# One level of Strassen's algorithm for the base product of a routed feed-forward kernel

## The diff under test

The square part of x times C (x: 1024 by 512, C: 512 by 512) is cut into 2 by 2 blocks, x into blocks of 512 tokens by 256, C into 256 by 256. Winograd's form of Strassen's algorithm is used: seven products of half size (P1 to P7) in place of eight, of the blocks and of the sums S1 to S4 of blocks of x and T1 to T4 of blocks of C. GpSimd makes the S sums in eight instructions of 512 columns each, after the x tiles have landed; VectorE makes the T sums from a float32 copy of C that ScalarE writes. Both are split into hi and lo again. The products' results are combined partly by accumulating in PSUM, partly by copies that ScalarE keeps and VectorE adds. The hi/lo split of C's blocks changes from 384 and 264 columns to 256 and 392, and leaves out the block of C that only occurs in sums (right half of rows 0 and 1). The diagonals of the first three blocks are added before their splits. The tiles' last steps are done in the order 0 to 7. The core of the diff:

```diff
-HALF_A = 3 * P
+HALF = D // 2
+HALF_A = HALF
...
+            return a[:, :, :].rearrange(flat3)[:, 0:4 * D * 2].rearrange("p (s g k t) -> p s g k t", s=4, g=2, k=2)
+        s_f, sx_hi, sx_lo = as_s(wm_f), as_s(wm_hi), as_s(wm_lo)
...
+        kept = c_f[:, :, :].rearrange(flat3).rearrange("p (n t c) -> p n t c", n=2, t=4)
+        p1_kept, p6_kept = kept[:, 0], kept[:, 1]
+        p7_kept = t_f[:, :, :, :].rearrange(flat4)[:, 0:4 * HALF].rearrange("p (t c) -> p t c", t=4)
...
+        z_banks = (0, 1)
+        S1, S2, S4, S3 = range(4)
+        T2, T1, T3, T4 = range(4)
+        T_READY = {T3: 1, T1: 2, T2: 3, T4: 4}
...
+            def x_block(i, j):
+                return x_f[:, 2 * i:2 * i + 2, 2 * j:2 * j + 2, :]
+            pool.wait_ge(m_lo_done, pieces_to(KC - 1))
+            pool.wait_ge(s_lo_done, pieces_to(KC - 1))
+            for g in range(2, GROUPS):
+                pool.wait_ge(x_in[g], 16)
+            for g in range(2):
+                nc.gpsimd.tensor_tensor(s_f[:, S1, g], x_block(1, 0)[:, g], x_block(1, 1)[:, g],
+                                        ALU.add).then_inc(s_summed, 1)
+            for g in range(2):
+                pool.wait_ge(x_in[g], 16)
+            pool.wait_ge(s_summed, 2)
+            for g in range(2):
+                nc.gpsimd.tensor_tensor(s_f[:, S2, g], s_f[:, S1, g], x_block(0, 0)[:, g],
+                                        ALU.subtract).then_inc(s_summed, 1)
+            pool.wait_ge(s_summed, 4)
+            for g in range(2):
+                nc.gpsimd.tensor_tensor(s_f[:, S4, g], x_block(0, 1)[:, g], s_f[:, S2, g],
+                                        ALU.subtract).then_inc(s_summed, 1)
+            for g in range(2):
+                nc.gpsimd.tensor_tensor(s_f[:, S3, g], x_block(0, 0)[:, g], x_block(1, 0)[:, g],
+                                        ALU.subtract).then_inc(s_summed, 1)
...
+                    if b < KC:
+                        a = D if lo and b < 2 else lo
+                        nc.scalar.copy(c_f[:, b, lo:lo + HALF], ps[:, bank, 0:HALF]).then_inc(c_copied, 1)
+                        nc.scalar.copy(r_hi[:, b, a:hi], ps[:, bank, a - lo:hi - lo]).then_inc(c_hi_done, 1)
...
+            act.wait_ge(c_summed, BLOCKS)
+            s_high(S1)
+            narrow_out(0)
+            s_high(S2)
+            narrow_out(1)
+            t_high(T2)
+            t_high(T1)
+            narrow_out(2)
+            s_high(S4)
+            narrow_out(3)
+            s_high(S3)
+            narrow_out(4)
+            t_high(T3)
+            t_high(T4)
+            for t in range(5, TILES):
+                narrow_out(t)
...
+            nc.scalar.copy(sums[:, 0:STAY, 0:HALF],
+                           bias_all[:, 0:HALF].unsqueeze(1).to_broadcast([P, STAY, HALF])
...
+            def p1_out(t):
+                act.wait_ge(p1_summed, t + 1)
+                nc.scalar.copy(p1_kept[:, t], ps[:, wide_banks[t], 0:HALF]).then_inc(p1_copied, 1)
+            act.wait_ge(t_summed, 4)
+            p1_out(0)
+            exp(0)
+            for t in range(1, STAY):
+                p1_out(t)
+            for t in range(STAY):
+                act.wait_ge(p6_summed, t + 1)
+                nc.scalar.copy(p6_kept[:, t], ps[:, wide_banks[t], HALF:]).then_inc(p6_copied, 1)
...
+            for z in range(2):
+                act.wait_ge(p7_summed, z + 1)
+                nc.scalar.copy(p7_kept[:, 2 * z:2 * z + 2], ps[:, z_banks[z], :].rearrange("p (t c) -> p t c", t=2)
+                               ).then_inc(p7_copied, 1)
...
+            for b in range(EARLY):
+                c_diagonal(b)
+            for b in range(EARLY):
                 c_low(b)
+            c_diagonal(KC - 1)
+            c_low(KC - 1)
             for g in range(1, GROUPS):
                 x_low(g)
             c_low(KC)
...
+            dve.wait_ge(c_copied, 2 * KC)
+            b00, b01, b10, b11 = (c_f[:, 2 * i:2 * i + 2, l * HALF:(l + 1) * HALF] for i in range(2) for l in range(2))
+            nc.vector.tensor_tensor(t_f[:, T3], b11, b01, ALU.subtract).then_inc(t_summed, 1)
+            nc.vector.tensor_tensor(t_f[:, T1], b01, b00, ALU.subtract).then_inc(t_summed, 1)
+            dve.wait_ge(t_summed, 1)
+            nc.vector.tensor_tensor(t_f[:, T2], t_f[:, T3], b00, ALU.add).then_inc(t_summed, 1)
+            dve.wait_ge(t_summed, 3)
+            nc.vector.tensor_tensor(t_f[:, T4], b10, t_f[:, T2], ALU.subtract).then_inc(t_summed, 1)
...
+            def s_split_low(s):
+                dve.wait_ge(sx_hi_done, s + 1)
+                nc.vector.tensor_tensor(sx_lo[:, s], s_f[:, s], sx_hi[:, s].bitcast(F32),
+                                        ALU.subtract).then_inc(sx_lo_done, 1)
...
+            s_split_low(S1)
+            s_split_low(S2)
+            t_split_low(T2)
+            t_split_low(T1)
+            s_split_low(S4)
+            s_split_low(S3)
+            t_split_low(T3)
+            t_split_low(T4)
...
+            dve.wait_ge(s_summed, 8)
+            dve.wait_ge(p1_copied, STAY)
+            nc.vector.tensor_tensor(c01, p1_kept, bias_of(1), ALU.add).then_inc(sums_step, 1)
+            nc.vector.tensor_tensor(c10, p1_kept, bias_of(0), ALU.add).then_inc(sums_step, 1)
             hgt_low(0)
...
+            dve.wait_ge(sums_step, 2)
+            for t in range(STAY):
+                dve.wait_ge(p5_summed, t + 1)
+                nc.vector.tensor_tensor(c11[:, t], ps[:, wide_banks[t], HALF:], c01[:, t],
+                                        ALU.add).then_inc(p5_added, 1)
...
+            dve.wait_ge(p5_added, STAY)
+            for n in (2, 3):
+                late_out(n)
...
+            dve.wait_ge(p6_copied, STAY)
+            nc.vector.tensor_tensor(c10, c10, p6_kept, ALU.add).then_inc(sums_step, 1)
...
+            dve.wait_ge(p7_copied, 2)
+            nc.vector.tensor_tensor(c11, c11, p7_kept, ALU.add).then_inc(sums_step, 1)
             hgt_low(1)
+            dve.wait_ge(sums_step, 4)
+            for z in range(2):
+                dve.wait_ge(p4_summed, z + 1)
+                mine = c10[:, 2 * z:2 * z + 2]
+                nc.vector.tensor_tensor(mine, ps[:, z_banks[z], :].rearrange("p (t c) -> p t c", t=2), mine,
+                                        ALU.add).then_inc(p4_added, 1)
...
+            def product(dst, t, left, right, clears):
+                for c in range(2):
+                    for n, (low_x, low_r) in enumerate(passes):
+                        mm = nc.tensor.matmul(dst, left(low_x, t, c), right(low_r, c),
+                                              start=(clears and c == 0 and n == 0), stop=(c == 1 and n == 2),
+                                              skip_group_check=True)
+                return mm
+            def a_block(i, j):
+                return lambda low, t, c: x_part(x_lo if low else x_hi, i * STAY + t, 2 * j + c)
+            def s_block(s):
+                return lambda low, t, c: (sx_lo if low else sx_hi)[:, s, t // 2, c, t % 2 * P:t % 2 * P + P]
+            def b_block(j, l):
+                return lambda low, c: (r_lo if low else r_hi)[:, 2 * j + c, l * HALF:(l + 1) * HALF]
+            def t_block(n):
+                return lambda low, c: (t_lo if low else t_hi)[:, n, c, :]
...
+            def z_half(t):
+                return ps[:, z_banks[t // 2], t % 2 * HALF:t % 2 * HALF + HALF]
...
-                    pe.wait_ge(late_added, 2)
+                    pe.wait_ge(late_added, 4)
...
-            for t in range(STAY - 1):
-                base(t)
+            pe.wait_ge(c_lo_done, 2 * KC)
+            for t in range(STAY):
+                product(left_half(t), t, a_block(0, 0), b_block(0, 0), True).then_inc(p1_summed, 1)
+            for t in range(STAY):
+                pe.wait_ge(p1_copied, t + 1)
+                product(left_half(t), t, a_block(0, 1), b_block(1, 0), False)
+            pe.wait_ge(sx_lo_done, S2 + 1)
+            pe.wait_ge(t_lo_done, T2 + 1)
+            for t in range(STAY):
+                product(right_half(t), t, s_block(S2), t_block(T2), False).then_inc(p6_summed, 1)
             turn(0, 0)
             turn(0, 1)
-            base(STAY - 1)
+            pe.wait_ge(sx_lo_done, S1 + 1)
+            pe.wait_ge(t_lo_done, T1 + 1)
+            for t in range(STAY):
+                pe.wait_ge(p6_copied, t + 1)
+                product(right_half(t), t, s_block(S1), t_block(T1), False).then_inc(p5_summed, 1)
             pe.wait_ge(narrow_copied, TILES)
             pe.wait_ge(hgt_lo_done, 2)
...
+            pe.wait_ge(sx_lo_done, S4 + 1)
+            for t in range(STAY):
+                pe.wait_ge(p5_added, t + 1)
+                product(right_half(t), t, s_block(S4), b_block(1, 1), False)
+            pe.wait_ge(sx_lo_done, S3 + 1)
+            pe.wait_ge(t_lo_done, T3 + 1)
+            pe.wait_ge(late_added, 2)
+            for t in range(STAY):
+                mm = product(z_half(t), t, s_block(S3), t_block(T3), t % 2 == 0)
+                if t % 2:
```

(145 more changed lines are left out.)

39 lines of the change are left out of this document (26 added, 13 removed).

## What the kernel has to compute

```python
def _L0_cond_ref(x, language_ids, W, Wr, A, B):
    base = jnp.einsum('btd,od->bto', x, W)
    logits = jnp.einsum('btd,ed->bte', x, Wr) + bias[:, None, :]   # bias: 5.0 at the tile's language
    topw, topi = jax.lax.top_k(logits, 2)
    weights = jax.nn.softmax(topw, axis=-1)
    gates = jnp.sum(jax.nn.one_hot(topi, 8) * weights[..., None], axis=-2)
    h = jnp.einsum('btd,erd->bter', x, A)
    return base + 2.0 * jnp.einsum('bter,bte,eor->bto', h, gates, B)

def _L0_ffn_ref(x, W_base, b_base, W_router, lora_A, lora_B):
    ...
    base = x @ W_base.T + b_base          # h, w: as h and gates above, with lora_A, W_router
    return base + 2.0 * jnp.einsum('ter,eor,te->to', h, lora_B, w)

out = x + _L0_ffn_ref(_L0_cond_ref(x, itok, cond_W, cond_Wr, cond_A, cond_B), ffn_W_base, ...)
```

## Baseline

| | |
|---|---|
| median of 3 runs | 76.22 us (76.04 to 77.05) |
| the profiled execution, its span | 77.04 us, 75.2 us |
| TensorE matmul busy | 71.6 us, 95%, 436 instructions |
| VectorE busy | 42.9 us, 57%, 110 instructions |
| ScalarE busy | 20.3 us, 27%, 38 instructions |
| GpSimd busy | 0.9 us, 1%, 7 instructions |
| chain of waits that ended last | TensorE 95%, of it line 520: 46% |

### Its profile

How to read it: one execution, slowest core, us unless ns; L and a number is a source line. 1 busy time by engine, 2 the same in 40 slices (tenths; PEclk the granted TensorE clock), 3 DMA queues, 4 the chain that set the end, 5 groups by cost and what they waited for, 6 DMA issues and landing times.

```text
span 75.2 us, 1105 instructions
## 1 busy us (share of the span) xinstructions
PE 71.6 (95%) x436; PEld 65.9 (88%) x436; DVE 42.9 (57%) x110; ACT 20.3 (27%) x38; POOL 0.9 (1%) x7
## 2 busy tenths in 40 slices
PE   4999999999999999999999999999999999999960
PEld 4989999999999999999888888998888889888950
DVE  0089899965669920000689209979894005296470
ACT  1532258245399323222930022001000005000000
POOL 4000000000000000000000000000000000000000
PEclk9999999999999999999999999999999999999999
DMA  0999999980000000000000000000000000029565
GB/s 8 264 363 345 382 413 421 418 317 25 0 0 0 0 0 0 0 9 0 0 0 4 0 0 0 0 9 0 0 0 0 0 0 0 0 107 384 206 236 182
DMA packets 3604, 7.70 MB, mean 102 GB/s; under 512 B 528, under 2 KB 1296, under 8 KB 3600
## 3 DMA queue, kind: packets, MB, share of 16 engines
q1 hardware_dynamic: 3312, 7.31, 26.2%
q10 hardware_dynamic: 288, 0.33, 1.3%
HBM read 5.54 MB, written 2.10 MB: 102 GB/s over the span
## 4 chain that ended last, share of the span: by engine, by line
PE 95%; DVE 1%; issue 0%
PE ps L520 46%; PE ps L461 26%; PE ps L559 17%; PE ps L450 4%; PE ps L554 2%; DVE x_f L443 1%; DVE zeros L269 0%
## 5 line engine op out<-in xcount | busy, mean ns | idle before, releaser
L520 PE MATMUL ps<-r_hi,x_hi 128*128 128x272 f32 (+1 forms) x64 | 21.9, 343 | 0.0
L520 PE MATMUL ps<-r_hi,x_lo 128*128 128x272 f32 (+1 forms) x64 | 21.9, 342 | 0.0
L520 PE MATMUL ps<-r_lo,x_hi 128*128 128x272 f32 (+1 forms) x64 | 21.9, 342 | 0.0
L520 PEld LDWEIGHTS ps<-r_hi,x_lo 128*128 128x128 f32 x64 | 12.0, 188 | 1.4
L520 PEld LDWEIGHTS ps<-r_hi,x_hi 128*128 128x128 f32 x64 | 12.0, 188 | 1.3
L520 PEld LDWEIGHTS ps<-r_lo,x_hi 128*128 128x128 f32 x64 | 12.0, 188 | 1.3
L389 DVE TENSOR_TENSOR hgt_lo<-ps,hgt_hi 128x512 fp32r<-128x512 f32 x4 | 2.6, 687 | 8.9 <-ACT hgt_hi L264 8.9
L439 DVE TENSOR_TENSOR x_f<-ps,x_f 128x512 f32<-128x512 f32 x7 | 4.8, 691 | 3.1 <-PE ps L559 3.1
L264 ACT CAST hgt_hi<-ps 128x512 fp32r<-128x512 f32 x4 | 2.2, 590 | 16.0 <-PE ps L554 16.0
L400 DVE SCALAR_TENSOR_TENSOR logits<-is_lang,narrow 128x64 f32<-128x64 f32 x1 | 0.2, 228 | 9.6 <-ACT narrow L250 9.6
L461 PE MATMUL ps<-wm_hi 128*128 128x384 f32 (+1 forms) x24 | 5.5, 358 | 0.0
(11 more groups left out here) (68 smaller groups left out, 100.9 us busy)
## 6 DMA issues: line engine op xcount, KB each, us to landing
x_f<-xt SPq DMA_DIRECT2D x4, 512.0 KB, 9.7
out<-x_f SPq DMA_DIRECT2D x7, 256.0 KB, 2.1
wm_f<-wm SPq DMA_DIRECT2D x3, 516.0 KB, 6.0
late_f<-s_late SPq DMA_DIRECT2D x1, 512.0 KB, 7.6
ar_f<-ar SPq DMA_DIRECT2D x1, 272.0 KB, 8.6
bias_all<-bias SPq DMA_DIRECT2D x1, 256.0 KB, 11.1
b_f<-b SPq DMA_DIRECT2D x1, 256.0 KB, 11.3
out<-x_f SPq DMA_DIRECT2D x2, 128.0 KB, 1.9
```

The lines of the kernel that those rows point to most:

```text
L520: mm = nc.tensor.matmul(dst, x_part(x_lo if low_x else x_hi, t, k), (r_lo if low_r else r_hi)[:, k, a:b], start=(k == 0 and n == 0), stop= ...
```

## A guess before measuring

The prediction took TensorE to bound the kernel, busy all through from the folded matrix on. Its terms were 76.2 - 2.4 (matmuls saved) + 2.2 (narrow products) + 0.4 (end) = 76.4 us, range 74.3 to 79.0.

## Timing with the edit

The kernel now needs 4.6% more time.

The changed kernel takes 80.22 us (79.71 to 81.17 in four runs) against 76.44 us for the kernel before (76.04 to 77.05 in four): a ratio of 1.046, 95% interval 1.039 to 1.052. It is slower by 4.6%.

The account below looks back on a forecast made before the run.

Parts of the forecast that it names:

- The matmuls saved: Base product on TensorE: 96 matmuls of 512 columns (22.1 us) become 168 of 256 (19.7 us), 2.4 us less.
- The narrow products: Narrow copies queue behind ScalarE's casts: TensorE waits 0.5 to 1 us, another 2 if GpSimd hinders VectorE; 2.2 us taken.
- The strongest way to the slower side: GpSimd blocks VectorE about 1.2 us at each of four sums, narrow copies slip 4 us and more: 78.7 us.
- The end: Before the last tiles: VectorE has four more adds where it waited 1.46 us, 0.4 us lost.

## Afterwards

### Why the prediction was wrong

The forecast was 76.4 us, the same as before within 2%, with a range up to 79.0 us; the kernel took 80.22 us and is 4.6% slower.

**The main cause.** The change gives GpSimd eight sums, and the last four fall on the time in which VectorE makes the low parts of x. These block each other: VectorE's three differences took 6.3 us and not 3.5 us. The T sums that follow came 3 us late, ScalarE's casts of them waited, and the copy that TensorE's next narrow product needs stood behind those casts in ScalarE's queue. TensorE idled 3.7 us and then ran some 3 us at half its clock. With GpSimd's sums cut to one column in 256, so all but left out, and nothing else changed the kernel took 75.07 us, a ratio of 0.979 to the kernel before in place of 1.046. It needs both partners: the kernel before with the same GpSimd sums added took 76.44 us, no change (ratio 1.001); the changed kernel with two places of ScalarE's queue reordered, so that no copy that TensorE needs stands behind a long wait for VectorE, took 75.83 us, a ratio of 0.988 (0.981 to 0.996), with the collision left in.

**The matmuls saved: right.** The forecast took 96 matmuls of 512 columns at 0.23 us against 168 of 256 columns at 0.117 us and got 2.4 us less. The base product went from 22.4 to 19.6 us, 2.8 us less: the count was right, and the matmuls with sums as operands follow each other every 0.114 to 0.118 us, no slower than the others. Most of the extra 0.4 us is rounding of the 512-column ones, which cost 0.233 us each.

**The narrow products: the mechanism right, the term mis-sized.** This is the step that failed. The forecast said that ScalarE's casts stand between the narrow copies, that the copies hang on VectorE's T sums, and that VectorE and GpSimd might hinder each other there. It priced the stage at 0.5 to 1 us without such a collision and at another 2 us with it, and took "2.2 us for the stage as the middle" (the middle of 0.5 and 3 us is 1.8). The stage lost 5.6 us. With GpSimd's sums cut to one column in 256 it lost 1.0 us, so the price without the collision was right; the collision cost 4.6 us and not 2. Nor was it a matter of chance: the subtraction for the low parts of x reads both its operands from SBUF, and so do GpSimd's sums, and in each of the five kernels that ran with the sums in full three such subtractions took 5.7 to 6.8 us and not 3.5 us. TensorE's wait in the changed kernel was 3.8 us. The clock was left out of the sum altogether: filling that wait with 15 useless matmuls, so that TensorE didn't idle, made the kernel 2.2 us faster (78.02 us), without shortening the wait.

**The strongest way to the slower side: right in kind, too small.** It had GpSimd block VectorE and the narrow copies slip by 4 us, and gave 78.7 us. The slip was about that (3.8 us of wait); what lacks to 80.2 us is of the size of the half clock's cost, 1.6 us by the profiles. A wait of TensorE was priced at its own length, though a wait of nearly 4 us cost about one and a half times that.

**The end: wrong, but small.** Four more adds of VectorE were to cost 0.4 us before the last tiles. The end took 10.21 us against 10.22: VectorE did them in time in which it had waited. Its wait before the first tile shrank from 1.46 to 0.26 us.

### What to carry to other kernels

Before work is given to GpSimd, look which VectorE instructions with two SBUF operands run at that time, and count each as blocked by up to one GpSimd instruction (here 1.17 us became up to 2.31 us); then follow the late VectorE through every in-order queue. A copy out of PSUM that TensorE needs must not stand behind an instruction that waits for a third engine: mending two such places here turned a ratio of 1.046 into one of 0.988. A TensorE gap of several microseconds is to be priced with the half-clock stretch that can follow it: 1.6 us here, behind a wait of 3.8 us.

### What the runs showed of the hardware

The collision behaves like a lock, and the trace shows its turns. Single instructions of the changed kernel: GpSimd's sums (POOL) and VectorE's subtractions for the low parts of x (DVE, x_lo):

```profile
21.95 1.30 POOL L268 TENSOR_TENSOR wm_f<-x_f,wm_f 128x512 f32<-128x512 f32 x1
22.48 1.85 DVE L413 TENSOR_TENSOR x_lo<-x_f,x_hi 128x1024 fp32r<-128x1024 f32 x1 [0.38 <-ACT x_hi L290]
23.20 2.29 POOL L268 TENSOR_TENSOR wm_f<-x_f,wm_f 128x512 f32<-128x512 f32 x1
24.25 2.31 DVE L413 TENSOR_TENSOR x_lo<-x_f,x_hi 128x1024 fp32r<-128x1024 f32 x1
25.45 2.27 POOL L271 TENSOR_TENSOR wm_f<-x_f 128x512 f32<-128x512 f32 x1
26.49 2.31 DVE L413 TENSOR_TENSOR x_lo<-x_f,x_hi 128x1024 fp32r<-128x1024 f32 x1
```

The first GpSimd instruction takes 1.30 us, to 23.25. The x_lo that starts at 22.48 ends at 24.33, 1.1 us after GpSimd had finished; undisturbed it takes 1.17 us (three took 3.50 us in the kernel before). The next GpSimd instruction starts at 23.20 and ends at 25.49, 1.2 us after VectorE had finished; undisturbed it takes 1.3 us. The records of neighbouring instructions overlap by 0.05 to 0.1 us, which covers most of what is lacking. So each waits out the other's whole instruction, and from then on they take turns at 2.3 us each, about 1.17 and 1.3 us added up. This agrees with the Trainium skill, "SBUF — State Buffer", section "Who interferes with whom", which has VectorE instructions with two SBUF inputs and GpSimd instructions that read SBUF exclude each other for a whole instruction. The same section says that a VectorE instruction with at most one SBUF input, outside the modes that use two ports, doesn't contend, and the trace agrees: GpSimd's first four sums, beside VectorE's subtractions out of PSUM, took 2.54 and 2.55 us a pair, 1.3 us each.

The fall of the clock came late. TensorE idled from 29.6 to 33.3 us; the clock was still 1.00 in that stretch and in the first matmuls behind it, and 0.50 only from about 34 to 37 us, so that it struck matmuls that had nothing to do with the wait. How much was lost to it differed between runs of one kernel: mean clocks of 0.978 and 0.957 for the changed kernel, and, with the casts of the T sums moved behind the narrow copies, 0.973 in two runs and 0.995 and 0.996 in the other two.
